# Gated attention and routed experts on one core: z kept as two f16 parts and turned by DMA, a reordered prologue, the gated bias laid down early, and the last two down products tile by tile

### Which function is being tuned?

```python
# x (2, 2048, 512), ctx (2, 154, 512), all float32
def xattn(Q, K, V):                      # linear attention, 16 heads of 64
    q, k, v = LN(Q) @ wq, LN(K) @ wk, LN(V) @ wv
    attn = einsum('bhqd,bhkd->bhqk', l2norm(q), l2norm(k))   # no softmax
    x = Q + einsum('bhqk,bhkd->bhqd', attn, v) @ wo + bo
    return x + gelu(LN(x) @ w1 + b1) @ w2 + b2               # 512 -> 2048 -> 512
def ffn(x):                              # 8 experts, each takes its 256 best rows of a batch
    Sm = softmax(x @ Wg.T)               # (b, s, 8)
    G, I = top_k(swapaxes(Sm, 1, 2), 256)
    out = gelu(x[I] @ W1[e] + b1[e]) @ W2[e] + b2[e]
    return zeros.at[I].add(G * out)
x = x + tanh(g_xattn) * xattn(LN(x), ctx, ctx)
x = x + tanh(g_ffn) * ffn(LN(x))         # the LN here is z below
```

### Which lines change?

z is made 64 times larger (XS), split once into two f16 parts (new event e: high part on ScalarE, low part on VectorE), and the parts are stored side by side in DRAM and turned by a DMA transpose for the router. The router weight has two f16 parts as well, side by side, and L makes eight f16 products per tile; the event H is gone. An expert phase gathers the parts and turns them by DMA directly, so that the split of tokens (T) is gone there. The start slots of the tiles and of some other events move. The prologue has a new order, its events have banks of their own, and the normalisation after the attention (f) is an event by itself. GpSimd lays bias times gate into the staging tile in slot 26 of the expert's phase (pre), VectorE adds gate times product, and the scaling ahead of the scatter is gone. In the last phase the last two down products go tile by tile.

```diff
-AUX = {"A", "B", "C", "D", "E", "F", "G", "H", "L", "pt", "k", "tt", "cp", "M"}
+AUX = {"A", "B", "C", "D", "E", "F", "G", "L", "pt", "k", "tt", "cp", "M"}
-START = (0, 5, 11, 16)
-ROUTE = (10, 16, 21, 26)
+START = (0, 6, 11, 16)
+ROUTE = (11, 17, 22, 28)
...
+FRONT = ("m0 m1 D0 E0 A1 N2 W0 W1 W2 W3 B1 W4 W5 W6 W7 C1 r0 r1 F0 D1 E1 A2 N3 u0 f0 Q2 B2 C2 F1 G0 D2 E2 A3 m2 f1 Q3 B3 C3 F2 G1 "
+         "D3 E3 m3 f2 w0 W8 W9 F3 G2 w1 f3 W10 W11 W12 W13 W14 W15 G3 w2 w3 w4 w5 r2 r3")
...
             put((6, 12, 17, 23)[j], ("Z", g - 1, j))
-            put(ROUTE[j], ("H", g - 1, j))
-            put(ROUTE[j] + 2 + j // 3, ("L", g - 1, j))
+            put((7, 13, 18, 24)[j], ("e", g - 1, j))
+            put(ROUTE[j], ("L", g - 1, j))
...
-            for off, name in ((0, "a"), (2, "B"), (2, "C"), (4, "d"), (7 + j % 2, "F"), (11, "g")):
+            for off, name in ((0, "a"), (2, "B"), (2, "C"), (4, "d"), ((8, 7, 7, 8)[j], "F"), ((11, 10, 10, 11)[j], "g")):
...
+    if i >= 0:
+        put(26, ("pre", i))
...
-    z_rows = [nc.dram_tensor(f"z_scratch{b}", (S, D), F32, kind="Internal").ap() for b in range(B)]
+    z_rows = [nc.dram_tensor(f"z_scratch{b}", (S, 2 * D), F16, kind="Internal").ap() for b in range(B)]
...
+    PRO_BANK = {"A": ("ph", 0), "G": ("ph", 0), "F": ("ph", 1), "B": ("pa", 0), "C": ("pa", 1), "D": ("py", 2), "E": ("py", 3)}
...
+            def turn_z(c, j):
...
+                sp.dma_start_transpose(out=zT_slot(c, j).rearrange("p h k n -> p (h k) n"),
+                                       in_=z_parts(c, j)).then_inc(s_zT[j % 2], 16)
...
-                sp.wait_ge(t_lo, TURN[i, q] + 1)
+                sp.wait_ge(s_g[q], GATHERED[i, q])
...
-                sp.dma_start_transpose(out=both_parts(buf)[:, :, at:at + P], in_=t_parts).then_inc(s_tT, 16)
+                sp.dma_start_transpose(out=both_parts(buf)[:, :, at:at + P], in_=zg[:, q, :]).then_inc(s_tT[q], 16)
...
-                    ch(pool.tensor_tensor(y, y, gs[:, e, at:at + 1].broadcast_to([P, D]), ALU.mult))
-                    ch.wait()
...
+            def gated_bias(i):
...
+                for n, y in enumerate(out_tiles(i)):
+                    at = 2 * of[0] + n
+                    pool.tensor_tensor(y, mb2[i % 2], gsb[:, e, at:at + 1].broadcast_to([P, D]), ALU.mult).then_inc(pre_done, 1)
...
+                    act.activation(z_parts(c, j)[:, 0:D], z_slot(c, j), ACT.Copy).then_inc(z_hi, 1)
...
-                STT(t_parts[:, D:2 * D], zg[:, q, :], XS, t_parts[:, 0:D], ALU.mult, ALU.subtract).then_inc(t_lo, 1)
+            def z_part(c, j):
+
+                v.wait_ge(z_hi, 4 * c + j + 1)
+                TT(z_parts(c, j)[:, D:2 * D], z_slot(c, j), z_parts(c, j)[:, 0:D], ALU.subtract).then_inc(z_lo, 1)
...
-                    STT(y, mb2[i % 2], 1.0 / Y_BACK, py[:, q, :], ALU.mult, ALU.add).then_inc(y_evac, 1)
+                    at = 2 * of[0] + n
+                    v.wait_ge(s2_done, g * FT + (FT - 1 + n if last else FT))
+                    v.wait_ge(pre_done, PRE[i] + n + 1)
+                    STT(y, py[:, q, :], gs[:, e, at:at + 1], y, ALU.mult, ALU.add).then_inc(y_evac, 1)
...
+            def last_down(g):
+
+                banks, early, late = y_banks(g), FT - 2, FT - 1
+                for f, j in ((early, 0), (early, 1), (early, 2), (late, 0), (late, 1), (late, 2), (early, 3), (late, 3)):
...
-                elif name == "H":
-                    pe.wait_ge(z_ready, 4 * i[0] + i[1] + 1)
-                    transposes(z_slot(*i), out)
...
-                        x = mm(out[:, 0:E], src[:, k, :], wgT[:, k, :], start=(k == 0), stop=(k == K - 1))
+                        mm(out[:, 0:2 * E], src[:, 0, k, :], wgT[:, k, :], start=(k == 0), stop=False, skip_group_check=True)
+                        x = mm(out[:, 0:E], src[:, 1, k, :], wgT[:, k, 0:E], start=False, stop=(k == K - 1), skip_group_check=True)
```

More of the change, by code:

```diff
@@ L76 @@
 STEPS = 8
-AUX = {"A", "B", "C", "D", "E", "F", "G", "H", "L", "pt", "k", "tt", "cp", "M"}
+AUX = {"A", "B", "C", "D", "E", "F", "G", "L", "pt", "k", "tt", "cp", "M"}
 AUX_ACT = {"A", "B", "C", "D", "E", "G"}
-START = (0, 5, 11, 16)
-ROUTE = (10, 16, 21, 26)
[L83 to L86, removed]
-def prologue_schedule():
[L90 to L96, removed]
+START = (0, 6, 11, 16)
+ROUTE = (11, 17, 22, 28)
+FRONT = ("m0 m1 D0 E0 A1 N2 W0 W1 W2 W3 B1 W4 W5 W6 W7 C1 r0 r1 F0 D1 E1 A2 N3 u0 f0 Q2 B2 C2 F1 G0 D2 E2 A3 m2 f1 Q3 B3 C3 F2 G1 "
+         "D3 E3 m3 f2 w0 W8 W9 F3 G2 w1 f3 W10 W11 W12 W13 W14 W15 G3 w2 w3 w4 w5 r2 r3")
+def prologue_schedule():
     out = [("P", i) for i in range(4)] + [("t", i) for i in range(3)] + [("P", i) for i in range(4, 8)]
     out += [("c", 0), ("K", 0)] + [("P", i) for i in range(8, 12)]
[L100 to L106, removed]
+    out += [("K", 1), ("V", 0), ("X", 0), ("V", 1), ("K", 2), ("V", 2)]
+    out += [("A", 0, 0), ("N", 0, 1), ("Q", 0, 1), ("B", 0, 0), ("C", 0, 0)]
+    for e in FRONT.split():
+        if e[0] in "mWw":
+            out.append((e[0], int(e[1:])))
+        elif e[0] in "ru":
+            out.append((e[0], 1, int(e[1:])))
+        else:
+            out.append((e[0], 0, int(e[1:])))
     return out
@@ L181, in phase_events @@
         for n in range(4):
-            put((5, 9, 15, 20)[n], ("pt", 0, n))
-    for k, (h, c, d) in enumerate(((5, 22, 25), (5, 27, 30), (6, 1, 5), (6, 6, 9), (6, 11, 15), (6, 16, 20), (6, 21, 25), (6, 26, 30))):
+            put((5, 10, 16, 22)[n], ("pt", 0, n))
+    for k, (h, c, d) in enumerate(((5, 24, 27), (5, 28, 31), (6, 1, 5), (6, 6, 11), (6, 12, 16), (6, 17, 22), (6, 23, 26), (6, 27, 30))):
         if g == h:
@@ L218, in phase_events @@
         for j in range(4):
[L219 to L225, removed]
+            put((5, 6, 10, 11)[j], ("Z", 7, j))
+            put((7, 8, 11, 12)[j], ("e", 7, j))
+            put((11, 12, 14, 15)[j], ("L", 7, j))
+        put(16, ("s1", 1), ("ex", 1), ("s2", 1), ("px", 1))
         for n in range(4):
-            put(19 + n, ("pt", 1, n))
+            put(20 + n, ("pt", 1, n))
     for k in range(STEPS):
-        for s, name in ((22 + 6 * k, "kc"), (26 + 6 * k, "k")):
+        for s, name in ((24 + 6 * k, "kc"), (28 + 6 * k, "k")):
             if g == DENSE + s // SLOTS:
@@ L237, in phase_events @@
     if i == 2:
[L238 to L243, removed]
+        put(7, ("th", 1))
+        put(8, ("tt", 1))
+        put(10, ("cp", 1))
+        lists(2, 1, 12)
+        put(18, ("gather", 3))
+        lists(0, 1, 19)
         put(25, ("T", 3, 2))
-        put(27, ("T", 3, 3))
+        put(26, ("T", 3, 3))
         lists(1, 1, 25)
@@ L357, in staging @@
         return (i // 2 % 2, i % 2) if i < HALVES else ((i + 1) % 2, None)
+    PRE = [sum(len(turn_tiles(k)) for k in range(i)) for i in range(len(ITEMS) + 1)]
     RING_END = {}
@@ L420, in build, with two, z_parts, z_turn @@
         zT = sb("zT", [P, K, P])
-        z_at = [z[:, 0, :], z[:, 1, :], sq[:, :], xn[:, :]]
-        zT_at = [zT[:, :, :], xT[:, :, :, :].rearrange("p h k n -> p (h k n)").bitcast(F32).rearrange("p (k n) -> p k n", k=K)]
+        def two(c, j):
+            return j % 2 if c == CHUNKS - 1 else 0
         def z_slot(c, j):
-            return z_at[j if c == CHUNKS - 1 else j % 2]
+            return (z[:, 0, :], sq[:, :])[two(c, j)]
+        def z_parts(c, j):
+            return (z[:, 1, :], xn[:, :])[two(c, j)].bitcast(F16)
         def zT_slot(c, j):
-            return zT_at[j % 2 if c == CHUNKS - 1 else 0]
+            turned = zT[:, :, :].rearrange("p k n -> p (k n)").bitcast(F16).rearrange("p (h k n) -> p h k n", h=2, k=K)
+            return (turned, xT[:, :, :, :])[two(c, j)]
+        def z_turn(c, j):
+            return 16 * (2 * c + j // 2 + 1)
         ctx_t = [z[:, 0, :], z[:, 1, :], zT[:, :, :].rearrange("p k n -> p (k n)")]
@@ L503, in bank_for @@
         def bank_for(e):
-            if e in PRO_FRONT:
-                return ph[:, "GF".index(e[0]), :]
+            if e in PRO:
+                name, q = PRO_BANK[e[0]]
+                return {"ph": ph, "pa": pa, "py": py}[name][:, q, :]
             return pa[:, U[e] % 2, :]
@@ L548, in build @@
         n_hi, n_lo, s_nT = sem("xn_high"), sem("xn_split"), sem("xn_turned")
-        t_hi, t_lo, s_tT = sem("token_high"), sem("token_split"), sem("token_turned")
+        z_hi, z_lo = sem("z_high"), sem("z_split")
+        s_zT = [sem(f"z_turned{j}") for j in range(2)]
+        s_tT = [sem(f"token_turned{q}") for q in range(4)]
         s_wst = sem("wp1_stored")
@@ L642, in build, with kv_at @@
         KV = {e: n for n, e in enumerate(kv_list())}
+        def kv_at(e):
+            return KV[e] % 4 if e[0] not in ("m", "W") else KV[e] % (4 if e[0] == "W" and e[1] >= 10 else 2)
+        BEFORE, user = {}, {}
+        for name, *i in PRO:
+            es = {"c": [("c", n) for n in range(3)], "K": [("K", i[0], h) for h in range(2)],
+                  "V": [("V", i[0], h) for h in range(2)]}.get(name, [(name, *i)])
+            for e in es:
```

(122 more changed lines are left out.)

50 lines of the change are left out of this document (23 added, 27 removed).

### Where does the old version spend its time?

One profiled execution on the slowest core, in us unless ns is written; L12 is line 12 of the kernel. 1 busy time (PEld: TensorE's weight loads), 2 busy tenths in 40 slices (PEclk: granted clock), 3 DMA queues, 4 the chain that ended last, 5 costly groups with the idle time before them and its releaser, 6 DMA issues.

```text
span 1980.3 us, 25749 instructions
## 1 busy us (share of the span) xinstructions
PE 1827.4 (92%) x9588; PEld 911.9 (46%) x9588; DVE 1274.1 (64%) x2951; ACT 679.3 (34%) x1035; POOL 425.2 (21%) x319
## 2 busy tenths in 40 slices
PE   4866899999999999998998999999999999999995
PEld 2432344444444444443443445666666444444442
DVE  7766677776676767767677767678556464554441
ACT  3122333222222222232222234445545444454441
POOL 3222231222322322313212200011221211303012
PEclk9887999999999999999999999999999999999998
DMA  5201343221223221321222245436645545535431
GB/s 197 78 11 70 86 106 80 54 48 49 59 59 96 53 51 52 64 59 38 54 59 48 48 139 170 134 99 192 168 136 129 162 119 152 160 110 151 134 106 22
DMA packets 250716, 188.28 MB, mean 95 GB/s; under 512 B 157587, under 2 KB 204835, under 8 KB 250335
## 3 DMA queue, kind: packets, MB, share of 16 engines
q1 hardware_dynamic: 243422, 169.84, 30.8%
q0 software_dynamic: 7168, 16.78, 4.6%
HBM read 121.57 MB, written 27.26 MB: 75 GB/s over the span
## 4 chain that ended last, share of the span: by engine, by line
PE 67%; DVE 22%; DMA 4%; ACT 3%; issue 2%; POOL 1%; SPq 0%; POOLq 0%; ACTq 0%; DVEq 0%
PE ph L1662 26%; PE py L1697 24%; PE pa L1662 12%; DVE sb_hreg L1480 2%; DMA sb_qreg<-sb_wp 2%; DVE sb_wp L1248 1%; DVE sb_nwt L1112 1%; DVE sb_nwt L1110 1%; PE pa L1742 1%; DVE sb_nwt L1141 1%; DVE sb_qreg L1150 1%; DVE sb_nwt L1114 1%; PE py L1662 1%; DVE sb_qb_xh L1201 1%; ACT sb_hreg L1053 1%
## 5 line engine op out<-in xcount | busy, mean ns | idle before, releaser
L1480 DVE SCALAR_TENSOR_TENSOR sb_hreg<-sb_hreg 128x512 f16<-128x512 f32 (+1 forms) x304 | 213.8, 704 | 358.5 <-ACT sb_hreg L1053 357.5
L1662 PE MATMUL ph<-sb_arena,sb_w 128*128 128x512 f16 (+1 forms) x1920 | 401.2, 360 | 8.7 <-DVE sb_w L1125 7.2
L1697 PE MATMUL py<-sb_w,sb_hreg 128*128 128x512 f16 x1728 | 399.2, 379 | 5.7 <-DVE sb_hreg L1480 5.6
L1697 PE MATMUL py<-sb_wq_wp,sb_hreg 128*128 128x512 f16 x1344 | 313.5, 379 | 13.0 <-DVE sb_hreg L1480 12.9
L1662 PE MATMUL ph<-sb_arena,sb_wq_wp 128*128 128x512 f16 (+1 forms) x1728 | 313.1, 332 | 0.0
L1662 PEld LDWEIGHTS ph<-sb_arena,sb_w 128*128 128x128 f16 x1920 | 187.6, 99 | 198.5 <-issue 16.0
L1697 PEld LDWEIGHTS py<-sb_w,sb_hreg 128*128 128x128 f16 x1728 | 167.5, 99 | 197.4 <-DVE sb_hreg L1480 10.7
L1662 PEld LDWEIGHTS ph<-sb_arena,sb_wq_wp 128*128 128x128 f16 x1728 | 168.5, 98 | 133.2
L1048 ACT ACTIVATE sb_hreg<-ph,sb_b1m 128x256 f32<-128x256 f32 (+1 forms) x176 | 100.1, 569 | 355.1 <-PE ph L1662 355.0
L1044 ACT ACTIVATE sb_hreg<-ph,sb_b1d 128x512 f32<-128x512 f32 x128 | 87.7, 685 | 339.1 <-PE ph L1662 339.0
L1697 PEld LDWEIGHTS py<-sb_wq_wp,sb_hreg 128*128 128x128 f16 x1344 | 129.0, 98 | 162.9 <-DVE sb_hreg L1480 20.1
(11 more groups left out here) (233 smaller groups left out, 1932.9 us busy)
## 6 DMA issues: line engine op xcount, KB each, us to landing
sb_wp<-in_L_ffn_W_dram SPq DMA_DIRECT2D x152, 512.0 KB, 4.4
sb_xin<-in_x_dram SPq DMA_DIRECT2D x32, 256.0 KB, 2.6
out_dram<-sb_arena SPq DMA_DIRECT2D x32, 256.0 KB, 2.4
z_scratch<-sb_z SPq DMA_DIRECT2D x30, 256.0 KB, 2.3
sb_z<-in_L_xattn_w_dram SPq DMA_DIRECT2D x22, 256.0 KB, 3.1
sb_rows<-in_L_ffn_b_dram SPq DMA_DIRECT2D x11, 256.0 KB, 5.0
sb_zT<-in_L_xattn_w_dram SPq DMA_DIRECT2D x10, 256.0 KB, 3.3
sb_arena<-in_L_xattn_wk_dram SPq DMA_DIRECT2D x4, 512.0 KB, 8.8
```

Source lines behind the costliest of these rows:

```text
L1480: STT(hT[:, i, 1, 0:N], gf[:, i, 0:N], HS, hT[:, i, 0, 0:N], ALU.mult, ALU.subtract).then_inc(h_split, 1)
L1662: x = mm(out, lhs(a, k), rhs(b, k), start=(k == 0 and i == 0), stop=(k == n - 1 and i == 2))
L1697: x = mm(py[:, q, :], hT[:, s % 2, a, j * P:(j + 1) * P], w_of(b), start=(s == 0 and i == 0), stop=(s == FT - 1 and i == 2))
```

### How long did it take before?

| | before |
|---|---|
| median of 3 runs | 1980.82 us |
| profiled execution | 1981.99 us, its span 1980.3 us |
| granted TensorE clock, mean | 0.977 |
| PE busy | 1827.4 us, 92% |
| DVE busy | 1274.1 us, 64% |
| ACT busy | 679.3 us, 34% |
| POOL busy | 425.2 us, 21% |
| 250 to 400 us: PE, DVE | 140.96, 107.33 of 150 us |
| 400 to 1150 us: PE, DVE | 718.44, 533.88 of 750 us |
| 1150 to 1960 us: PE, DVE | 791.62, 463.50 of 810 us |

### What did the forecast say?

TensorE, busy 96 to 98% in dense and expert phases, was taken to set the pace. Gains of 32 + 4 + 3 + 12 + 8 = 59 us, less some 3 us of VectorE collisions, gave 1925 us, range 1902 to 1948.

### Faster or slower?

The kernel now needs 2.6% less time.

The changed kernel takes 1930.38 us (median of 4 runs, 1924.66 to 1933.89) against 1981.59 us before: ratio 0.9741, 95% interval 0.971 to 0.9772, so 51 us less. The forecast was 1925 us, with a range of 1902 to 1948. The profiled execution of the changed kernel took 1933.89 us, the longest of its four.

The account below looks back on a forecast made before the run.

Parts of the forecast that it names:

- Router path: Dense and first expert phases: f16 instead of f32 router work frees 32 us of TensorE, plus 4 us waiting on copied tiles.
- Moved slots: Dense phases: new start slots, with 32 more DMA transposes sharing the queue, cut the wait for the turned q by 3 us.
- Prologue: From 100 to 200 us: private banks and deeper interleaving return some 12 of the 33 us that TensorE idles.
- New collisions on VectorE: Allowance on VectorE for added conflicts, some 3 us taken off the summed gain.
- End: After the last product: no scaling per tile and three tiles finished earlier make it 8 us shorter.
- The strongest other side: Dense phases: z store and transpose delay q's transpose 3 us on 28 tiles, prologue gains nothing; 2020 us; slower 0.03.

### Why was the prediction right on the total, and which of its steps failed?

The measured time, 1930.4 us, is 5 us from the forecast of 1925, and the direction was right. The main cause is two changes of like size. The router path went from f32 transposes and f32 logits on TensorE to f16 parts turned by DMA; with it, the private banks and the new end alone, on the old order of the prologue and the old slots, the kernel took 1952.5 us against 1982.5 us, 30 us less, of which its trace puts 26.5 us in dense phases 1 to 7 (dense phase 0 is the first; 1 to 4, which repeat one plan, are called steady) and 8.7 us in the last expert phase and the end, against 5.4 us lost up to the end of phase 0. The new order of the prologue gives the rest: putting the old order back costs 16 us (1946.8 against 1930.4 us), and with the old slots in both kernels it is 24 us (1952.5 against 1928.5 us). Of these 24, the traces put 20.8 us ahead of the first hidden product and 6.0 in dense phases 1 to 7, against 2.3 lost in phase 0. In the four steady ones of them, which give 6.0 us, the plan and the waits (5.1 us each) are the same and only the stretches of lower granted clock differ; whether the order brings that about is not shown. The sum of the prediction came out well because a term that was too low and terms that were too high cancelled: that is luck.

- **Router path: 32 us of work and 4 us of waiting for copied tiles, forecast to return nearly one for one.** The work was sized rightly: 1.25 us of stream a tile became 0.20 us, 33.6 us in all. What failed is the 4 us of waiting and the last four tiles. With router path and end alone, TensorE is busy 27.5 us less in dense phases 1 to 7, which route 28 of the 32 tiles (29.4 us of the 33.6), but it is idle 0.9 us longer: the 1.1 us wait for the copied tile is gone in each steady phase, and the wait for the turned q grew by the same 1.1 us (4.0 to 5.1). These phases are 26.5 us shorter, where seven eighths of the forecast 36 would be 31.5. The first expert phase, which routes the last four tiles, gained nothing (52.4 to 52.6 us), as TensorE waits 2.4 us there for turned z tiles. In the changed kernel the exchange is worse: with the logits made six times, 4.0 us of products came back in each steady phase and the phase grew by only 2.0 us (129.7 to 131.7), while the wait for the turned q fell from 3.1 to 1.0 us. So the chain that ends in the turned q is nearly as long there as TensorE's own stream, although TensorE is busy about 97% of such a phase.
- On the weights of TensorE the Trainium skill, page "TensorE: Matmul & The Clock Gate", section "Weight-path perf modes", says that the fast weight load is on for 128 weights when the type is not FP32. By that rule f16 tiles load faster than f32 ones, and the trace agrees: one load took 192 ns for the f32 z tile and 96 ns for an f16 one.
- **Moved slots, 3 us less waiting for the turned q forecast.** The moved slots alone, on the kernel before, gave 4.6 us (1978.0 against 1982.6); in the changed kernel, putting the old slots back changed nothing (1928.5 against 1930.4 us, within the intervals). So in the changed kernel this term is nothing. The prediction looked at the wait only. The slots do help a steady phase, by about 3 us on the old kernel: half by waiting less, half because a 3.08 us wait was followed by a granted clock of 0.58 and 24 products of 7.03 us instead of 5.34. But they lengthen phase 0, in which the dense weights are still being split, by 5 us in the changed kernel (148.2 to 153.2) and by 8.6 us in the old one (142.1 to 150.7). That was not foreseen.
- The same page of the Trainium skill, section "HAM oscillation", tells that waits for DMA between bursts of products bring the clock down. The trace of before agrees at that wait (0.58 behind it, 1.00 from 7 us on), though not each time: with router path and end alone, a wait of the same 3.08 us was followed by 24 products in 5.34 us, and a wait of 2.02 us in the same phase by 24 products in 7.03 us.
- **Prologue: 12 of the 33 us that TensorE idles from 100 to 200 us, to be returned by private banks and a deeper interleaving.** This term was mis-sized. The first hidden product starts 18.6 us earlier (191.2 to 172.6), and the old order in the changed kernel put it at 193.9: the order does it, and the banks alone return nothing. TensorE also ran from 100 to 200 us at a granted clock of 0.90 to 0.93 instead of 0.80, which the forecast left out.
- **New collisions on VectorE: 3 us.** Far too low. Phase 0 alone grew by 11.1 us: TensorE is idle 6.1 us more there (its waits for VectorE went from 8.5 to 14.8 us), and the same 578 products keep it busy 5.0 us more (134.9 instead of 129.9 us) at a granted clock of 0.94 instead of 0.98. It looks as if the phase gave back what the prologue had won, but with the old order in the changed kernel it still took 152.0 us. The moved slots are 5 of the 11 us. Late weights are another hold on the phase: with six landing buffers instead of three, it took 146.2 us and the kernel 1922.1. With old slots and old order it was still 145.9 us, 4 over before, half of it idle time (14.0 us instead of 12.2) and half busy time at a lower clock (131.8 us instead of 129.9); which of the banks and the remaining edits brings this about was not tried.
- **End: 8 us, from no scaling ahead of the scatter and three tiles finished earlier.** Right in size: from the last product to the end it was 20.8 us and is 13.5 us, 7.3 less. The two means were not tried apart, so their shares stay open.
- **The strongest other side: the z store and transpose would delay the q transpose that TensorE waits for by 3 us on each of 28 tiles, to 2020 us.** It did not come. 32 more transposes by DMA (3.2 us to land, in the median) left TensorE's waits for the turned q and x at 27.8 us in all, against 25.0. In phases 5 and 6 single waits for the turned x of 2.6 and 3.3 us are new, and these two phases gained 3.5 and 3.8 us where phases 1 to 4 gained 5 to 7.

### What carries over to other kernels?

Work taken off the busiest engine is worth what remains after its next wait: count, in one steady phase, the waits that stand behind it, and expect them to grow. Putting the removed work back as idle repetitions is a cheap way to learn the rate of exchange; in the changed kernel here it was one half (2.0 us for 4.0), while the removal itself, on the old slots, had returned 4.4 us of 5.3 in a steady phase whose clock did not change. When the plan of a loop is moved, cost its first turn by itself, since there the loop shares its engines with the loading of weights, and a schedule that helps the steady turns (3 us each) can lose more in the first (5 to 9 us, once).

### What was not expected of the hardware?

A wait of TensorE can cost more than itself: 3.08 us idle for a DMA, then a granted clock of 0.58 and 1.7 us lost on the 24 products behind it. The length of the wait alone does not tell whether this happens. In the changed kernel a wait of 1.99 us was followed by it, and that is why one of its steady phases took 131.4 us and the other three 129.6 or 129.7:

```profile
408.21 7.03 PE L1711 MATMUL pa<-sb_wq_wp,sb_qreg 128*128 128x512 f16 x24 [1.99 <-DMA sb_qreg<-sb_wp]
```

With router path and end alone, the two waits of one steady phase (471 to 603 us) show the longer one without the loss and the shorter one with it:

```profile
502.45 5.34 PE L1711 MATMUL pa<-sb_wq_wp,sb_qreg 128*128 128x512 f16 x24 [3.08 <-DMA sb_qreg<-sb_wp]
554.22 7.03 PE L1711 MATMUL pa<-sb_wq_wp,sb_qreg 128*128 128x512 f16 x24 [2.02 <-DMA sb_qreg<-sb_wp]
```

In the changed kernel with the old slots, steady phases with the same 5.1 us of waits took 130.5, 132.2, 130.4 and 132.2 us: steps of 1.7 us between equal phases are the price of one such stretch. What decides it is not shown by these runs.

Small f16 products came cheap: eight of them, each with a weight load of its own, took 0.20 us of the stream, 25 ns each, though each is listed with 166 to 170 ns. The mean of a group tells how long one product takes from start to end; what many of them cost is read from the starts.
